# A fused retention, two-way scan and routed FFN: unit 1's spreads and unit 2's delta reordered, gates one pair later

## The edit

The text rows' load moves from ScalarE's queue to the head of SyncE's. The first norm's two roots become two GpSimd instructions of half the size. TensorE turns the normed text rows ahead of the values, and prepares the delta weights ahead of the first score. In unit 1 TensorE's spreads, sums, and the projections for unit 2 change places, with one clock-keeping matmul more; GpSimd makes unit 2's delta and delta times x right behind pair 1; ScalarE's steps for unit 2 and its copies come about one pair later. The gate and the skip product stand at pair 3 in unit 1 and at pair 2 in units 2 to 4. In unit 3 ScalarE takes two silus of z before that of x.

```diff
@@ -186,7 +186,7 @@
         mean_done, var_done, ve_done = sem("mean_done"), sem("squares_summed"), sem("variance_done")
         middle_done, resid_done = sem("middle_subtracted"), sem("resid_done")
         ln = sem("norm_step")
-        rooted = sem("norm_roots_done")
+        rooted, text_rooted = sem("norm_roots_done"), sem("text_root_done")
         xn_turned, xn_copied = sem("normed_turned"), sem("normed_copied")
         z_mm, z_copied, z_done = sem("gate_multiplied"), sem("gate_copied"), sem("gate_silu_done")
         conv_mm, silu_done = sem("conv_multiplied"), sem("silu_done")
@@ -273,6 +273,11 @@
             before = c - 1 if d == 0 else c + 1
             return UNITS.index((d, before)) if 0 <= before < NC else None
 
+        def gate_at(u):
+
+
+            return 3 if u == 1 else 2 if u < NU - 1 else 1
+
         def last_unit(c):
             return max(k for k in range(NU) if UNITS[k][1] == c)
 
@@ -321,6 +326,7 @@
 
         @block.sync
         def _(sp):
+            sp.dma_start(resid[:, NI:NT, :], T["txt"].rearrange("p (t d) -> p t d", d=DM)).then_inc(txt_in, 16)
             sp.dma_start(front[0:FIRST_ROWS, 0:first_w], T["first"]).then_inc(x_in, 16)
 
             for i in range(8):
@@ -381,10 +387,14 @@
 
                 c = NORM_ORDER[n]
                 if n == 0:
-                    pool.wait_ge(ln, ln_at(0, 7))
+
+                    for k, steps in ((1, 6), (0, 7)):
+                        pool.wait_ge(ln, ln_at(0, steps))
+                        last = g_.tensor_tensor(stat[:, c, RSTD + k, :], stat[:, c, VE + k, :], minus_half[:, 0, :], ALU.pow)
+                        last.then_inc(rooted if k else text_rooted, 1)
                 else:
                     pool.wait_ge(ve_done, n)
-                g_.tensor_tensor(stat[:, c, RSTD:RSTD + 2, :], stat[:, c, VE:VE + 2, :], minus_half[:, :, :], ALU.pow).then_inc(rooted, 1)
+                    g_.tensor_tensor(stat[:, c, RSTD:RSTD + 2, :], stat[:, c, VE:VE + 2, :], minus_half[:, :, :], ALU.pow).then_inc(rooted, 1)
 
             def roots3(m):
                 c = FINAL_ORDER[m]
@@ -457,14 +467,17 @@
                         half_c_product(u, j)
                     if u == 0 and j == 4:
                         g_.memset(xl_t[:, :], 1.0).then_inc(ones_row, 1)
-                    if j == 3 and 0 < u < NU - 1:
+                    if j == 3 and 1 < u < NU - 1:
                         finish_delta(u + 1)
-                    if j == 4 and 0 < u < NU - 1:
+                    if j == 4 and 1 < u < NU - 1:
                         delta_x(u + 1)
                     if j == 1:
                         drive_product(u, 0)
-                    if j == (3 if u == 0 else 4) and len(pool_pairs(u)) > 1:
+                    if j == (3, 1, 4, 4, 4, 4)[u] and len(pool_pairs(u)) > 1:
                         drive_product(u, 1)
+                    if (u, j) == (1, 1):
+                        finish_delta(2)
+                        delta_x(2)
 
 
             for m, c in enumerate(FINAL_ORDER):
@@ -480,7 +493,6 @@
         @block.scalar
         def _(act):
             a = nc.scalar
-            act.dma_start(resid[:, NI:NT, :], T["txt"].rearrange("p (t d) -> p t d", d=DM)).then_inc(txt_in, 16)
             act.dma_start(packs["mix"][:, :], T["pack_mix"]).then_inc(mix_in, 16)
             act.dma_start(packs["dt"][0:RK, :], T["pack_dt"]).then_inc(dt_in, 16)
             act.dma_start(packs["ssm"][:, :], T["pack_ssm"]).then_inc(ssm_in, 16)
@@ -577,10 +589,10 @@
                 nc.scalar.preload_act_table_set("silu_and_others")
                 if u == 1:
                     silu_z(0)
-                silu_x(u, SIDE)
                 if u == 3:
                     silu_z(1)
                     silu_z(2)
+                silu_x(u, SIDE)
                 if u > 2:
                     silu_z(u)
                 nc.scalar.preload_act_table_set("natural_log_exp_and_others")
@@ -717,10 +729,10 @@
             z_copy(1)
             for u in range(1, NU):
                 for j in range(PAIRS):
+                    if pair(u, j) + 2 < NU * PAIRS:
+                        decays(pair(u, j) + 2)
                     if (u, j) == (1, 1):
                         session(2)
-                    if pair(u, j) + 2 < NU * PAIRS:
-                        decays(pair(u, j) + 2)
                     if (u, j) == (NU - 2, 5):
                         copy_out(u - 1)
                         mean_and_squares3(0)
@@ -728,18 +740,20 @@
                         middle3(0)
                     if (u, j) == (1, 0):
                         normed(1)
-                    if (u, j) == (1, 4):
+                    if (u, j) == (1, 5):
                         z_copy(2)
+                    if (u, j) == (1, 6):
                         new_resid(1)
                     if u + 1 < NU:
+
                         if j == 0 and u > 1:
                             session(u + 1)
-                        if j == 1:
+                        if j == (1 if u > 1 else 2):
                             raw(u + 1)
-                        if j == 2:
+                        if j == (2 if u > 1 else 3):
                             softplus(u + 1)
                             b_copy(u + 1)
-                        if j == 3:
+                        if j == (3 if u > 1 else 4):
                             c_copy(u + 1)
                     if (u, j) == (NU - 1, 0):
                         turned(0)
@@ -1001,14 +1015,13 @@
             for i in range(2):
                 mm(bank[2 + i][:, :], W["w_kk"], x_t[:, cols(i)]).then_inc(k_mm, 1)
                 mm(bank[i][:, :], W["w_qq"], x_t[:, cols(i)]).then_inc(q_mm, 1)
+            pe.wait_ge(mix_in, 16)
+            turn(2)
             for s in range(NI):
                 last = mm(bank[4][:, s * DM:(s + 1) * DM], x_t[:, s * P:(s + 1) * P], W["w_v"])
             last.then_inc(v_mm, 1)
-
-            pe.wait_ge(mix_in, 16)
-            turn(2)
+            prepare_delta()
             score(0)
-            prepare_delta()
             conv_x(0, Y_BANK)
             score(1)
             raw_delta(0)
@@ -1127,34 +1140,34 @@
 
             J = PAIRS
             deltas(J + 2)
+            drives(J + 3)
             turn(1)
             sums(2)
             sums(3)
-            drives(J + 3)
+            deltas(J + 3)
             sums(4)
             sums(5)
             conv_x(2, SIDE)
-
-            deltas(J + 3)
             sums(6)
             sums(7)
+
+            spreads(J + 4, J + 5)
             raw_delta(2)
-
-            spreads(J + 4, J + 5)
             skip(1)
+
+            spreads(J + 5, J + 6)
             b_rows(2)
-
-            spreads(J + 5, J + 6)
             sums(J)
             sums(J + 1)
+
+            deltas(J + 6)
             c_rows(2)
 
-            deltas(J + 6)
+            spreads(J + 7, J + 8)
             sums(J + 2)
             sums(J + 3)
             conv_z(2)
-
-            spreads(J + 7, J + 8)
+            keep_clock(J + 8)
             project(0)
             for J in range(PAIRS + 6, END):
                 u, j = divmod(J, PAIRS)
@@ -1172,16 +1185,17 @@
                         spreads(J + 2, J + 3)
                     else:
                         deltas(J + 2)
-                if j == 1:
+                if u + 1 < NU:
+                    if j == 1:
+                        raw_delta(u + 1)
+                    if j == 2:
+                        b_rows(u + 1)
+                if j == gate_at(u):
                     skip(u)
                 if J % 2 == 0 and (u, j) not in ((NU - 1, 0), (NU - 1, 4)):
                     sums(J - 2)
                     sums(J - 1)
                 if u + 1 < NU:
-                    if j == 1:
-                        raw_delta(u + 1)
-                    if j == 2:
-                        b_rows(u + 1)
                     if j == 3:
                         c_rows(u + 1)
                     if j == 4:
@@ -1305,8 +1319,8 @@
                     lambda: v.tensor_tensor(xm, x, over(st(MEAN), DM), ALU.subtract),
                     lambda: v.tensor_tensor(xn, xm, xm, ALU.mult),
                     lambda: v.tensor_reduce(st(VAR), xn, AX_X, ALU.add),
+                    lambda: v.tensor_scalar(st(VE + 1), st(VAR), (1.0 + EPS) / DM, EPS * EPS, ALU.mult, ALU.add),
                     lambda: v.tensor_scalar(st(VE), st(VAR), 1.0 / DM, EPS, ALU.mult, ALU.add),
-                    lambda: v.tensor_scalar(st(VE + 1), st(VAR), (1.0 + EPS) / DM, EPS * EPS, ALU.mult, ALU.add),
                     lambda: v.tensor_tensor(x_rms[:, c, :, :, :], twice, factor, ALU.mult),
                     lambda: v.tensor_tensor(xn, xm, over(st(RSTD), DM), ALU.mult),
                     lambda: v.scalar_tensor_tensor(x, xn, 2.0, x, ALU.mult, ALU.add),
@@ -1318,6 +1332,8 @@
                         dve.wait_ge(txt_in, 16)
                     if i == 7:
                         dve.wait_ge(rooted, n + 1)
+                    if i == 8:
```

(3 more changed lines are left out.)

## What the kernel has to compute

```python
h = retention(x)                        # (gamma * (q @ k.T)) @ v @ Wo, then PReLU: 1024 image rows
h = concatenate([h, txt])               # 512 text rows follow
n = layernorm(h)
def block(n, ...):                      # once forwards, once on the flipped rows; both are added
    xz = rmsnorm(n) @ in_proj.T; xh, z = split(xz)
    xc = silu(causal_conv4(xh))
    dt, B, C = split(xc @ x_proj.T)
    delta = softplus(dt @ dt_w.T + dt_b)
    # 128 channels x 16 states, over 1536 rows
    h_t = exp(delta * A) * h_(t-1) + delta * B * xc
    y = (sum over states of h_t * C + xc * D) * silu(z)
    return y @ out_proj.T + n
h = h + block_fw(n) + block_bw(n)
h = h + ffn_of_the_511_highest_rows(layernorm(h)) + layernorm(h)
```

## The kernel as it stood

| | |
|---|---|
| time, median of 3 runs | 243.06 us (242.66 to 243.81) |
| the profiled execution's own time | 245.15 us |
| its span on the slowest core (core 7) | 243.4 us |
| spans of the 8 cores | 236.8 to 243.4 us |
| TensorE busy | 224.2 us (92%) |
| VectorE busy | 210.6 us (87%) |
| GpSimd busy | 162.9 us (67%) |
| ScalarE busy | 143.6 us (59%) |

### One profiled run, no edit

How to read it: one execution, slowest core, us unless ns; L and a number is a source line. 1 busy time by engine, 2 the same in 40 slices (tenths; PEclk the granted TensorE clock), 3 DMA queues, 4 the chain that set the end, 5 groups by cost and what they waited for, 6 DMA issues and landing times.

```text
span 243.4 us, 3304 instructions; the slowest of 8 cores (236.8 to 243.4 us)
## 1 busy us (share of the span) xinstructions
PE 224.2 (92%) x983; PEld 86.1 (35%) x983; DVE 210.6 (87%) x263; ACT 143.6 (59%) x291; POOL 162.9 (67%) x92
## 2 busy tenths in 40 slices
PE   7999889999999998997999999999989998998960
PEld 3532234224322325222343334333342252245630
DVE  2458989989996995569999999999999999798993
ACT  2257333999686954379645794559768176544610
POOL 3320046596486999676999899989998697481101
PEclk9999999999999996899999999999999799999985
DMA  6589644100344203442014430444124000000003
GB/s 139 197 210 304 188 57 59 23 0 3 39 51 55 28 4 34 47 58 35 4 22 48 58 45 3 48 57 51 20 29 49 8 3 0 0 1 4 0 0 65
DMA packets 7448, 12.43 MB, mean 51 GB/s; under 512 B 1956, under 2 KB 2212, under 8 KB 7432
## 3 DMA queue, kind: packets, MB, share of 16 engines
q1 hardware_dynamic: 6992, 11.24, 28.6%
q10 hardware_dynamic: 440, 1.00, 1.3%
HBM read 6.07 MB, written 0.39 MB: 27 GB/s over the span
## 4 chain that ended last, share of the span: by engine, by line
PE 64%; DVE 15%; ACT 7%; issue 7%; DMA 3%; POOL 1%; DVEq 0%; POOLq 0%
PE psum L792 64%; DVE states L1486 3%; DMA resid<-in_txt 3%; DVE states L1352 3%; ACT psum L622 2%; DVE states L1395 2%; DVE states L1481 1%; ACT x_sq L510 1%; PE psum L838 1%; POOL stat L387 1%; ACT resid L550 1%; POOL du L378 1%; ACT L577 1%; DVE gamma L1395 1%; DVE x_rms L1570 0%
## 5 line engine op out<-in xcount | busy, mean ns | idle before, releaser
L622 ACT ACTIVATE psum<-psum,a_neg 128x512 f32<-128x512 f32 x96 | 60.0, 660 | 34.3 <-PE psum L792 33.9
L792 PE MATMUL psum<-delta,pick 32*128 32x512 f32 x192 | 66.9, 640 | 0.5 <-DVE gamma L1395 0.4
L415 POOL TENSOR_TENSOR front<-gamma,c_all 128x1024 f32<-128x1024 f32 x24 | 56.4, 2368 | 9.2 <-DVE gamma L1395 7.3
L415 POOL TENSOR_TENSOR front<-states,c_all 128x1024 f32<-128x1024 f32 x19 | 44.7, 2365 | 15.0 <-PE psum L792 4.6
L1352 DVE TENSOR_TENSOR states<-psum,b_all 128x1024 f32<-128x1024 f32 x37 | 44.8, 1211 | 9.8 <-issue 8.8
L792 PE MATMUL psum<-du,pick 32*128 32x512 f32 x148 | 49.6, 644 | 1.9 <-POOL du L378 0.8
L1395 DVE TENSOR_TENSOR_SCAN states<-psum,states 128x512 f32<-128x512 f32 x38 | 46.0, 1250 | 1.0 <-ACT psum L622 0.9
L792 PEld LDWEIGHTS psum<-delta,pick 32*128 32x128 f32 x192 | 21.1, 185 | 35.5 <-issue 32.8
L1395 DVE TENSOR_TENSOR_SCAN gamma<-psum,gamma,states 128x512 f32<-128x512 f32 x24 | 29.1, 1267 | 0.0
L430 POOL TENSOR_TENSOR u_drive<-u_drive,b_all 128x1024 f32<-128x1024 f32 x11 | 26.0, 2361 | 0.0
L792 PE MATMUL psum<-front,ssm_weights 128*32 128x512 f32 x176 | 25.6, 624 | 0.0
(11 more groups left out here) (153 smaller groups left out, 313.4 us busy)
## 6 DMA issues: line engine op xcount, KB each, us to landing
u_drive<-du SPq DMA_DIRECT2D x22, 256.0 KB
gamma<-in_gamma_t SPq DMA_DIRECT2D x8, 512.0 KB, 10.0
ssm_weights<-in_pack_ssm ACTq DMA_DIRECT2D x1, 708.0 KB, 8.7
front<-in_first SPq DMA_DIRECT2D x1, 504.0 KB, 5.9
ffn_weights<-in_pack_ffn SPq DMA_DIRECT2D x1, 360.0 KB, 14.3
out<-x_rms SPq DMA_DIRECT2D x1, 256.0 KB, 2.7
mix_weights<-in_pack_mix ACTq DMA_DIRECT2D x1, 128.5 KB, 7.8
resid<-in_txt ACTq DMA_DIRECT2D x1, 128.0 KB, 6.7
```

Of the source, the lines that this page charges most:

```text
L415: g_.tensor_tensor(y_part(J), states_of(d, 2 * j, 2), c_all[:, u % 2, :].rearrange("p (o t) -> p o t", o=1).to_broadcast([P, 2, CH]), ALU. ...
L622: a.activation(o[:, :], o[:, :], ACT.Exp, scale=a_neg[:, n:n + 1]).then_inc(decay_done, 1)
L792: return t_.matmul(o, lhsT, rhs, start=start, stop=stop, **kw)
```

## A guess before measuring

VectorE's scans should set the pace in unit 1 and early unit 2, with TensorE feeding them late. From 243.1 us, minus 3.8 (clock), 0.5 (stall net), 0.7 (gate) and 0.3 (text rows) gave 237.8 us, range 234.5 to 241.0.

## Timing with the edit

Change in run time: +1.4%.

| | before | changed |
|---|---|---|
| time, median | 243.44 us (4 runs) | 246.59 us (4 runs) |
| ratio, 95% interval | | 1.0137 [1.0096, 1.0178] |
| slowest core's span | 243.4 us | 244.8 us |
| fastest core's span | 236.8 us | 240.2 us |

The account below looks back on a forecast made before the run.

Parts of the forecast that it names:

- The clock drop goes with the 1.59 us stall, worth 3.8 us: Unit 2's first spread: removing the weight load's wait for GpSimd's delta product ends the following clock drop, saving 3.8 us.
- the rival that the prediction named: Unit 1: early delta delays GpSimd's C products about 2.5 us, TensorE waits, clock falls: 245 us; chance of slower 0.08.
- A full-clock core's 236.8 us bears this out: Whole kernel: core 1's span of 236.8 us before the change was taken to support the forecast of 237.8 us.
- The stall gives 1.6 us and the clock-keeping takes back 1.1: Start of unit 2: the removed stall saves 1.6 us, added clock-keeping matmuls cost an estimated 1.1, entered as 0.5 net.
- The later gate gives 0.7 us: VectorE's gate, waiting 2.81 us for ScalarE's silu: one pair later saves 0.7 us, as the table load still delays decays.
- The text rows give 0.3 us: Start of TensorE's chain: the earlier text rows shift it little, since its order holds the same work, saving 0.3 us.

## Review

### Why the prediction was wrong

The prediction was 237.8 us, faster, with a range from 234.5 to 241.0; measured were 246.6 us against 243.4. Two parts of the change cost most of that, and one gained some. Below, "first delta" is the start of VectorE's first sum for delta, and pair 17 and pair 46 stand for the starts of VectorE's products with B for the second pair of unit 2 and the last but one of unit 5.

**The main cause on the slowest core, which the prediction didn't have: the B rows.** It priced the later gates and skip products alone and put at nothing that the diff also makes TensorE's projection for the next unit's B (the B rows) ahead of the skip product and the sums of pair 2. The B rows wait for ScalarE's delta. TensorE stood 5.2 us there over the kernel, 0.4 before; 2.06 us of it in unit 2, behind which the clock fell to its lower level on five of eight cores. With the B rows put back behind the skip and the sums, and nothing else undone, the kernel took 243.94 us, 1.0002 [0.9972, 1.0032] of before, which took 244.09 us on the same chip. From pair 17 to pair 46 that kernel took 103.3 us on every core; the changed one took 104.6 where the clock held and 106.2 where it fell.

**This is not the whole loss.** Over all eight cores the mean span was 239.5 us before, 242.9 after the change, 240.7 with the B rows alone put back, and 241.0 with unit 1's part alone undone (TensorE's and GpSimd's order, ScalarE's steps and the gate there). So each of the two costs about 2 us on the mean core. That the slowest core comes back to 1.0002 with one of them still there is in part luck: the later gates' gain of 1.1 us is in it, and the slowest core of the kernel before stood 2.3 us above its mean core, against 1.2 us in that kernel. With unit 1's part alone undone the time was 244.71 us, 1.0047 [1.0007, 1.0087] of before.

**"The clock drop goes with the 1.59 us stall, worth 3.8 us": this step failed.** The prediction read the stall as what separates slow cores from quick ones. But all eight cores had it before (1.56 to 1.61 us of the weight load's time, 0.73 to 0.78 us of the matmuls'), and on two of them, cores 1 and 4, the clock stayed whole; on the other six it was at 0.58 to 0.86 from 90 to 102 us. After the change the stall was gone. In its profile the clock was whole there on six of eight cores, but with the same unit 1 and only the B rows put back it fell there on six of eight again. So taking the stall away did not take the fall away: waits of up to 1.27 us for the products with C stood in its place. Of the 6.6 us between the spans of core 1 and core 7 before, 3.5 arose between the first delta and pair 17, where core 7's clock fell; 1.7 were there at the first delta already. The 3.8 us were not the worth of that place in the new order either: where the clock was whole, pair 17 had come 75.0 us behind the first delta before the change and came 77.5 us behind it after; where it fell, 76.6 to 78.9 and 79.1.

What took the time in unit 1: GpSimd now makes delta and delta times x, and its second product with B, ahead of the product with C of pair 10, which started 5.6 us later than before (66.1 against 60.5 us behind the first delta). TensorE, in order, then stood 0.58 and 1.26 us for the products with C, where it had stood 0.76 for delta times x, and spent another 1.02 us on the added clock-keeping matmul: 2.1 us more, of the 2.5 lost. With unit 1's part alone undone pair 17 came after 75.0 us again on five cores, which shows that the loss lies in this part; its split is read from the timeline and not shown, for with GpSimd's second product with B put back the 0.58 us wait went and only 0.2 us came back. The mechanism is that of the rival that the prediction named (products with C late, TensorE waiting), whose outcome, slower, it gave 0.08; the delay was 5.6 us where the rival had 2.5.

**"A full-clock core's 236.8 us bears this out": failed with it.** That span belonged to the old order at whole clock. The new order's own full-clock core took 240.2 us. It was also a span set beside a time: in the profiled execution before, the time was 245.15 us where the slowest span was 243.4.

**"The stall gives 1.6 us and the clock-keeping takes back 1.1": the second size held (1.02 us measured).** The first was read from the weight load, while the matmuls stood still for 0.76 us only, and the 1.84 us of new waits for GpSimd swallowed it. The sum also counted the stall twice in part: the stretch of 90 to 102 us from which the 3.8 us were read holds the stall's end on core 7 (91.99 us) and not on core 1 (90.07 us).

**"The later gate gives 0.7 us": right in kind, and nearly in size.** The gate's wait of 2.81 us went, and the decays behind the table load held VectorE 1.83 us, as foreseen. Between the kernel with the gates early and that with the gates late, both with the B rows in their old place, pair 17 to pair 46 took 104.4 and 103.3 us: 1.1 us gained, the order of the silus in unit 3 included.

**"The text rows give 0.3 us": wrong sign.** They landed earlier (2.6 to 3.6 us after issue instead of 4.8 to 6.9), but TensorE's first work waits for the image rows, whose load now stands behind them in the queue. The first delta came at 21.4 us instead of 21.0 in the mean, and with this part undone alone at 20.9 us. In the profiles of the other kernels that keep the new text order it came at 21.0 to 21.4, so the loss is small and near the scatter.

The Trainium skill, "TensorE: Matmul & The Clock Gate", section "What's actually happening", says that throttled is the default and activity releases it, and that the gate's sampling runs freely and isn't tied to the kernel's start. It would account for one thing seen here: the same 2.06 us wait in unit 2 brought the clock down on core 1 and not on core 3. No run here shows that the phase of the sampling is the reason.

What stays open: which cores fall in which execution, and why, with the same TensorE order in unit 1, fewer fell there with the new text order and the late gates than before the change (three of eight against six).

### What to carry to other kernels

Where one instruction moves past another on an in-order engine, ask of both what they wait for: the B rows had 0.4 us of idle time behind 2 us of skip and sums, and 5.2 us ahead of them. Price a stall that will be removed only after looking at what the engine that feeds it stops doing meanwhile; here GpSimd's early delta was paid with late products that the same TensorE needs. Before a stall is taken for what makes a core slow, look for it on the quickest core. The core with the whole clock tells what the old order would take without the clock's fall, and nothing about a new order. And look at the mean core beside the slowest: a part put back may bring the slowest core home while another loss is still there.

### What the runs showed of the hardware

In unit 2 of the changed kernel TensorE's matmuls waited 1.05 to 1.09 us and then 2.06 us; they were busy for some 4 of the 7 us from 106 to 113 us on cores 1 and 3. The clock then fell to the lower of its two levels (1.2 instead of 2.4 GHz) on five cores and stayed whole on three: with the same 2.06 us wait, two matmuls took 2.07 us on core 1 and 1.12 us on core 3. With the second wait gone and the first still there, it stayed whole on all eight.

A much smaller wait can stand before a fall: in unit 1 before the change no core's matmuls waited more than 0.78 us between 84 and 96 us, they were busy for 11.2 to 11.3 of the 12 us from 88 to 100, and the clock fell on six of eight cores and stayed whole on two.

What a fall costs depends on its place. It cost 1.6 us in unit 2 (106.2 against 104.6 us) and 3.1 us in unit 1 before the change (78.1 against 75.0 us, granted clock 0.72 from 90 to 102 us); on core 5, where the clock was 0.86 in that stretch, it cost 1.6 us (76.6). In the kernel with the B rows put back, cores 0 and 1 had a granted clock of 0.79 from 180 to 188 us and took 103.3 us from pair 17 to pair 46 (unit 2's second product with B to unit 5's last but one), as the others did: nothing. VectorE was busy for 7.9 of those 8 us. Whether a fall comes isn't set by the kernel alone; with two places for one, a core can meet both, as core 0 of the changed kernel did.
